# State-space stage: the scan's second input in PSUM, and the banks shared out anew

## Chip, cores and metric

One Trainium2 chip, all 8 cores of its two dies. The batch of 32 images is split into 4 images for each core, and every core runs the same program with no exchange between them. The metric is the device time of the slowest core in microseconds, lower is better.

## What is computed

A tower of eight sublayers over 49 tokens of 128 features for each image, each sublayer followed by a layer norm. The change touches one of them, a bidirectional state-space (Mamba) layer with inner width 256 and 16 states, run once forwards and once backwards over the tokens:

```python
x, z = split(u @ in_w.T)                      # 256 and 256
x = silu(depthwise_conv(x, 4 taps) + conv_b)
dt, Bm, Cm = split(x @ xproj_w.T)             # 32, 16, 16
delta = softplus(dt @ dt_w.T + dt_b)
dA  = exp(delta[..., None] * -exp(A_log))     # (b, l, 256, 16)
dBu = delta[..., None] * Bm[:, :, None, :] * x[..., None]
h_t = dA_t * h_{t-1} + dBu_t                  # for t along the 49 tokens
y_t = sum over the 16 states of h_t * C_t
out = (y + x * D_skip) * silu(z) @ out_w.T
```

## The kernel before, in words

`mamba` (L731) holds features on the 128 partitions and the 196 tokens of a core (4 images of 49) along the free dimension. The 256 inner channels are K = 2 halves of 128. The 16 states are NG = 4 groups of G = 4. A chunk is (direction d, state group g, half k): 16 chunks, numbered c, each a tile of 128 x 784 (4 states x 196 tokens); a group i is the pair of chunks 2i and 2i+1, which share B and C, so there are 8 groups, 0 to 3 forwards and 4 to 7 backwards. Everything is ordered by hand: each engine has its own instruction list, run in order, and waits on semaphores.

For each chunk, in the order in which data flows:

- TensorE, once for a group: `spread_b` (L803) and `spread_c` (L811) spread four rows of B, or of C, over all partitions with four bf16 matmuls of 196 columns. B of group i goes to banks 0 and 1 or 4 and 5 in turn (`b_bank`, L778), C to banks 2 and 3. The spreads of group i+2 are issued after the sums of group i, so they are two groups ahead of their use.
- ScalarE: four `exp` instructions (L908) make the decay `da` of the chunk, after the scan of chunk c-2 has freed the buffer. After the first chunk of a group it copies C of this group, 784 columns, from PSUM to the tile `cs` (L914).
- VectorE: `inputs` (L1000, the instruction of L1008) multiplies B from PSUM by `du` and writes `db`, one of two SBUF tiles; it is issued one chunk ahead. Then the scan (L1031), h = da*h + db, reads `da` and `db`, both SBUF, and writes `hs`, SBUF.
- GpSimd (L928): `hc` = `hs` * `cs`, for all chunks but the last, which VectorE takes (L1038).
- TensorE: `sum_states` (L819) adds the four states of the chunk with the identity, in f32, eight passes, into bank 6 for k = 0 and bank 7 for k = 1, over the four groups of a direction.

`keep(0)` (L1011) is VectorE's reading of the forward sums after the scan of chunk 9; the sums of chunk 8 wait for it, since they start the banks anew. `keep(1)` reads the backward sums at the end, half by half: each half waits for its own bank, does three small instructions (L1017, L1019, L1020), and the output projection takes it (L851). TensorE's list in the loop of L841 to L848 is: sums of (i, 0), spread B of i+2, sums of (i, 1), spread C of i+2. Before this stage come a mixture of experts and its norm, after it the experts stage, whose work is full of matmuls.

Of the kernel before, what the change touches and what calls it, by code (L numbers as in the profile page):

```python
# [11 lines left out]
ALU = mybir.AluOpType  # L12
# [9 lines left out]
TOK = BATCH * NPOS  # L22
# [708 lines left out]
def mamba(core):  # L731
# [13 lines left out]
    def carve(cols):  # L745
        taken[0] += cols
        assert taken[0] <= r1.shape[1]
        return r1[:, taken[0] - cols:taken[0]]
# [4 lines left out]
    da = [[carve(G * TOK).rearrange("p (n x) -> p n x", n=G) for _ in range(2)] for _ in range(2)]  # L753
    db, hs, hc, cs = ([carve(G * TOK).rearrange("p (n x) -> p n x", n=G) for _ in range(2)] for _ in range(4))

    one_e, small, poly, corr = db[0], hs[0], hs[1], hc[0]
    vec = [core.vec(f"ss_vec{d}", 0, 46).rearrange("p (k v) -> p k v", k=K) for d in range(2)]
# [3 lines left out]
    with ExitStack() as ctx:  # L761
# [12 lines left out]
        s_b, s_c, s_ck, s_da, s_db, s_sc, s_hc, s_y, s_out, s_gated, s_y2 = (sem(n) for n in (  # L774
            "b_spread", "c_spread", "c_copied", "decay_ready", "input_ready", "scanned", "read_out", "y_mm", "y_kept", "gated", "out_mm"))
        two = lambda bank: ps[:, bank:bank + 2, 0:K * TOK]
        pair = lambda ap: ap.rearrange("p (b n) x -> p b (n x)", b=2)
        b_bank = lambda i: 4 * (i % 2)  # L778
        chunks = [(d, g, k) for d in range(2) for g in range(NG) for k in range(K)]
# [3 lines left out]
        with nc.Block() as block:  # L783
            @block.tensor
            def _(pe):
# [17 lines left out]
                def spread_b(i):  # L803
                    d, g = groups[i]
                    if i >= 2:
                        pe.wait_ge(s_db, K * (i - 1))
                    for n in range(G):
                        mm = pe.matmul(ps[:, b_bank(i) + n // 2, (n % 2) * TOK:(n % 2 + 1) * TOK], sel[:, G * g + n, :], parts[:, d, :], start=True, stop=True)
                    mm.then_inc(s_b, 1)

                def spread_c(i):  # L811
                    d, g = groups[i]
                    if i:
                        pe.wait_ge(s_ck, i)
                    for n in range(G):
                        mm = pe.matmul(ps[:, 2 + n // 2, (n % 2) * TOK:(n % 2 + 1) * TOK], sel[:, S + G * g + n, :], parts[:, d, :], start=True, stop=True)
                    mm.then_inc(s_c, 1)

                def sum_states(i, k):  # L819
                    d, g = groups[i]  # L820
                    c = K * i + k
                    if g == 0 and d:
                        pe.wait_ge(s_out, k + 1)
                    if c == LAST:
                        pe.wait_ge(s_last_hc, 1)
                    else:
                        pe.wait_ge(s_hc, c + 1)
                    for n in range(G):
                        mm = pe.matmul(ps[:, 6 + k, 0:TOK], core.ident[:, :], hc[c % 2][:, n, :], start=(g == 0 and n == 0),  # L829
                                       stop=(g == NG - 1 and n == G - 1))  # L830
                    mm.then_inc(s_y, 1)
# [4 lines left out]
                spread_b(0)  # L836
                spread_c(0)
                pe.wait_ge(s_dl, 2)
                spread_b(1)
                spread_c(1)  # L840
                for i in range(len(groups)):  # L841
                    more = i + 2 < len(groups)
                    sum_states(i, 0)
                    if more:
                        spread_b(i + 2)
                    sum_states(i, 1)
                    if more:
                        spread_c(i + 2)  # L848
                for k in range(K):
# [6 lines left out]
            def _(act):  # L856
# [42 lines left out]
                next_part(slice(96, D), 2)  # L899
                act.wait_ge(s_neg, 3)  # L900
                for c, (d, g, k) in enumerate(chunks):
                    i = c // K
                    if g == 0 and k == 0:
                        act.wait_ge(s_dl, d + 1)
                    if c >= 2:
                        act.wait_ge(s_sc, c - 1)
                    for n in range(G):
                        act.activation(by_pos(da[d][c % 2][:, n, :])[:, :, body[d]], by_pos(delta[:, K * d + k, :])[:, :, body[d]], ACT.Exp,  # L908
                                       scale=neg_a[:, K * d + k, G * g + n:G * g + n + 1]).then_inc(s_da, 1)
                    if k == 0:  # L910
                        act.wait_ge(s_c, i + 1)
                        if i >= 2:
                            act.wait_ge(s_hc, K * (i - 1))
                        act.copy(pair(cs[i % 2]), two(2)).then_inc(s_ck, 1)  # L914
                n_act(act)

            @block.gpsimd
            def _(pool):
# [4 lines left out]
                for c in range(LAST):  # L923
                    pool.wait_ge(s_ck, c // K + 1)
                    pool.wait_ge(s_sc, c + 1)
                    if c >= 2:
                        pool.wait_ge(s_y, c - 1)
                    pool.tensor_tensor(flat(hc[c % 2]), flat(hs[c % 2]), flat(cs[c // K % 2]), ALU.mult).then_inc(s_hc, 1)  # L928

            @block.vector  # L930
            def _(dve):
# [68 lines left out]
                def inputs(c):  # L1000
# [4 lines left out]
                    if c >= 2:  # L1005
                        dve.wait_ge(s_sc, c - 1)
                    spread_b = two(b_bank(i)).rearrange("p b (n x) -> p b n x", n=2)
                    dve.tensor_tensor(db[c % 2].rearrange("p (b n) x -> p b n x", b=2), spread_b,  # L1008
                                      du[:, K * d + k, :].unsqueeze(1).unsqueeze(1).broadcast_to([D, 2, 2, TOK]), ALU.mult).then_inc(s_db, 1)

                def keep(d):  # L1011
                    for k in range(K):
                        dve.wait_ge(s_y, K * NG * d + K * (NG - 1) + k + 1)
                        if d == 0:
                            dve.scalar_tensor_tensor(y[:, k, :], xc[:, k, :], vec[d][:, k, 6:7], ps[:, 6 + k, 0:TOK], ALU.mult, ALU.add).then_inc(s_out, 1)
                        else:
                            step.link(dve.scalar_tensor_tensor(x[:, k, :], xc[:, K + k, :], vec[d][:, k, 6:7], ps[:, 6 + k, 0:TOK], ALU.mult, ALU.add))  # L1017
                            dve.wait_ge(s_out, k + 1)
# [5 lines left out]
                for c, (d, g, k) in enumerate(chunks):  # L1024
# [4 lines left out]
                    if c >= 2:  # L1029
                        dve.wait_ge(s_hc, c - 1)  # L1030
                    dve.tensor_tensor_scan(flow(flat(hs[c % 2]), d), flow(flat(da[d][c % 2]), d), flow(flat(db[c % 2]), d), 0.0,  # L1031
                                           ALU.mult, ALU.add).then_inc(s_sc, 1)
                    if d and g == 0 and k == K - 1:
                        keep(0)
                dve.wait_ge(s_sc, LAST + 1)
                dve.wait_ge(s_ck, len(groups))
                dve.wait_ge(s_y, LAST - 1)
# [1535 lines left out]
```

## Time and profile before

| | us |
|---|---|
| median of 3 runs | 886.84 |
| lowest and highest run | 882.81, 890.71 |
| profiled execution, span of its slowest core (core 2) | 891.1 |
| profiled execution, spans of all cores | 870.3 to 891.1 |
| state-space loop in it, first scan to last scan's end | 108.97 to 163.24 |

The profiled execution is one run with its own clock history; its record is the span of the slowest core, measured from the first to the last instruction, 0.4 above the highest timed run and 4.3 above the median. Durations below are read from that execution on core 2. DVE is VectorE, ACT ScalarE, POOL GpSimd, PE TensorE; PEclk is TensorE's granted clock as a share of full speed.

### The profile page before, as it was taken

To read this page: it belongs to the slowest core of one execution; us is meant where nothing else is said; L and a number is where in the kernel's file an instruction comes from. 1 tells how busy PE (TensorE), PEld (TensorE's weight loads), DVE (VectorE), ACT (ScalarE), POOL (GpSimd) and SP (SyncE) were. 2 spreads that over 40 slices of the span, in tenths; PEclk is the share of its full clock that TensorE was granted. 3 is DMA by queue.
4 is the path that set the end of the run, shared out by engine and by line. 5 is a ranking of instruction groups with operands and counts; after the bars stand their busy time and mean duration, and the time that the engine had idled before them with its cause. 6 is when DMAs were issued, how large, how long until landed. Compare 5 with 4: busy or idle time off the path is not lost. (4 is left out here: it accounts for less than half of the span.)

```text
span 891.1 us, 14822 instructions; the slowest of 8 cores (870.3 to 891.1 us)
## 1 busy us (share of the span) xinstructions
PE 638.1 (72%) x5729; PEld 464.8 (52%) x5729; DVE 581.5 (65%) x1439; ACT 342.3 (38%) x908; POOL 93.6 (11%) x169
## 2 busy tenths in 40 slices
PE   4795365576999886665656565666599589799777
PEld 2585255465889772222222222222299349798666
DVE  1377799757744528888888888888821455365643
ACT  2234655124657663333333333333333334222233
POOL 0000155211231200000000000000000000630200
PEclk9897589888888878899999999999989798899979
DMA  9990000001132138000000000000099002595200
GB/s 265 334 351 19 0 0 1 0 1 65 49 113 95 48 117 286 1 1 2 1 2 1 2 2 2 1 1 2 1 283 307 0 1 89 120 273 175 64 0 5
DMA packets 13744, 68.66 MB, mean 77 GB/s; under 512 B 1520, under 2 KB 4970, under 8 KB 10474
## 3 DMA queue, kind: packets, MB, share of 16 engines
q1 hardware_dynamic: 13674, 67.72, 23.4%
q8 instruction: 45, 0.74, 0.3%
q14 instruction: 25, 0.20, 0.1%
HBM read 67.56 MB, written 0.15 MB: 76 GB/s over the span
## 5 line engine op out<-in xcount | busy, mean ns | idle before, releaser
L1587 PE MATMUL banks<-region,el_ht 128*32 128x512 f16 x3136 | 194.0, 391 | 121.8 <-DVE el_ht L1642 118.9
L1587 PEld LDWEIGHTS banks<-region,el_ht 128*32 128x32 f16 x3136 | 76.0, 98 | 239.6 <-DVE el_ht L1642 167.8
L1604 ACT ACTIVATE el_z<-el_z,wh_scale 128x96 f32<-128x96 f32 x196 | 64.6, 350 | 180.3 <-DVE el_z L1622 180.3
L1622 DVE TENSOR_REDUCE el_z<-el_zt 128x96 f32<-128x480 f32 x98 | 64.9, 706 | 1.7
L1622 DVE TENSOR_REDUCE el_z<-region 128x96 f32<-128x480 f32 x98 | 64.2, 697 | 0.0
L2183 PE MATMUL banks<-h,region 128*128 128x196 f32 x320 | 60.6, 341 | 1.8 <-DMA region<-in_m_w 1.5
L2183 PEld LDWEIGHTS banks<-h,region 128*128 128x128 f32 x320 | 56.6, 199 | 2.5 <-issue 1.8
L1237 PE MATMUL banks<-region 128*128 128x196 f32 x256 | 55.3, 377 | 0.2 <-ACT region L1348 0.2
L1237 PEld LDWEIGHTS banks<-region 128*128 128x128 f32 x256 | 51.3, 222 | 1.5 <-issue 0.9
L829 PE MATMUL banks<-region,ident 128*128 128x196 f32 x128 | 29.9, 386 | 26.4 <-POOL region L928 22.8
L2244 DVE TENSOR_TENSOR region<-m_sg,banks 128x392 f32<-128x392 f32 x40 | 22.5, 561 | 32.9 <-ACT m_sg L2232 32.9
L2232 ACT ACTIVATE m_sg<-banks 128x392 f32<-128x392 f32 x40 | 19.9, 498 | 62.1 <-PE banks L2183 62.1
L1987 POOL MEMSET region<- 49x16 f32 x2 | 0.2, 122 | 407.2 <-POOLq L1691 407.2
L1348 ACT ACTIVATE region<-banks,wh_bias,wh_scale 128x196 f32<-128x196 f32 x64 | 36.3, 670 | 13.1 <-PE banks L1237 13.1
L829 PEld LDWEIGHTS banks<-region,ident 128*128 128x128 f32 x128 | 25.1, 223 | 30.1 <-POOL region L928 26.2
L1031 DVE TENSOR_TENSOR_SCAN region<-region 128x784 f32<-128x784 f32 x16 | 39.1, 2452 | 0.0
L2192 PE MATMUL banks<-region 128*128 128x196 f32 x160 | 33.1, 343 | 8.2 <-DVE region L2253 8.2
L1614 DVE STREAM_TRANSPOSE region<-banks 128x512 f32<-128x512 f32 x49 | 34.8, 709 | 3.5 <-PE banks L1587 3.5
L1479 DVE SCALAR_TENSOR_TENSOR region<-region,wh_scale 128x768 f16<-128x768 f32 (+1 forms) x32 | 22.6, 747 | 20.4 <-ACT region L1358 20.4
L1614 DVE STREAM_TRANSPOSE el_zt<-banks 128x512 f32<-128x512 f32 x49 | 34.7, 709 | 0.0
L908 ACT ACTIVATE region<-region,ss_neg_a 128x192 f32<-128x192 f32 x64 | 23.9, 446 | 27.6 <-DVE region L1031 25.7
L1606 ACT ACTIVATE el_tc<-el_cell 128x32 f32<-128x32 f32 x98 | 22.6, 231 | 29.8 <-DVE el_cell L1633 29.8
(412 smaller groups left out, 1186.6 us busy)
## 6 DMA issues: line engine op xcount, KB each, us to landing
region<-in_m_w SPq DMA_DIRECT2D x16, 960.0 KB, 12.9
region<-in_moe_w SPq DMA_DIRECT2D x4, 2048.0 KB, 25.0
region<-in_el_wi SPq DMA_DIRECT2D x8, 1024.0 KB, 4.9
region<-in_el_wh SPq DMA_DIRECT2D x4, 2048.0 KB, 31.2
region<-in_eb_w SPq DMA_DIRECT2D x4, 1920.0 KB, 16.7
region<-m_comb SPq DMA_DIRECT2D x16, 392.0 KB
region<-in_ef_w SPq DMA_DIRECT2D x4, 1024.0 KB, 8.7
region<-m_comb SPq DMA_DIRECT2D x16, 98.0 KB
```

Of the source, the lines that this page charges most:

```text
L829: mm = pe.matmul(ps[:, 6 + k, 0:TOK], core.ident[:, :], hc[c % 2][:, n, :], start=(g == 0 and n == 0), stop=(g == NG - 1 and n == G - 1))
L908: act.activation(by_pos(da[d][c % 2][:, n, :])[:, :, body[d]], by_pos(delta[:, K * d + k, :])[:, :, body[d]], ACT.Exp, scale=neg_a[:, K * ...
L1031: dve.tensor_tensor_scan(flow(flat(hs[c % 2]), d), flow(flat(da[d][c % 2]), d), flow(flat(db[c % 2]), d), 0.0, ALU.mult, ALU.add).then_inc ...
L1237: mm = pe.matmul(ps[:, z_bank(u), i * TOK:(i + 1) * TOK], halves(core.lx(d))[:, k, g * D:(g + 1) * D], xs[e % 2][:, k, :], start=(k == 0), ...
L1348: ins = act.activation(zx[:, d, :, at:at + BATCH].rearrange("p n b -> p b n"), by_pos(ps[:, z_bank(u), i * TOK:(i + 1) * TOK]), ACT.Identi ...
L1479: ins = dve.scalar_tensor_tensor(core.wh_parts(c)[:, x, 1, :], core.wh(c)[:, x, :], scale(s), core.wh_parts(c)[:, x, 0, :], ALU.mult, ALU. ...
L1587: mm = pe.matmul(ps[32 * j:32 * j + 32, d, 0:WIDE], ht[d][:, k, 32 * e:32 * e + 32], parts[:, d, k, e, j, :, :], start=(n == 0), stop=(n = ...
L1604: act.activation(z[d][:, gate], z[d][:, gate], ACT.Sigmoid, scale=unscale).then_inc(s_gate[d], 1)
L1614: dve.transpose(zt[d][:, :, 0:PLANES - 1, :].rearrange("p x w r -> p x (w r)"), ps[:, d, 0:WIDE].rearrange("p (x c) -> p x c", c=(PLANES - ...
L1622: dve.tensor_reduce(z[d][:, gate].rearrange("p (x r) -> p x r", r=R), zt[d][:, gate.start // R:gate.stop // R, :, :].rearrange("p x w r -> ...
L2183: mm = pe.matmul(ps[:, bank(p) + j, i * TOK:(i + 1) * TOK], w[:, j, u * D:(u + 1) * D], h[:, :], start=True, stop=True)
L2192: mm = pe.matmul(ps[:, 6, 0:TOK], core.m64(g % M64_SLOTS)[1][:, u, :], hu[:, at:at + TOK], start=False, stop=(p == PAIRS - 1 and i == 1))
```

## The change

The tile `db`, the product B*du, moves from SBUF to PSUM: banks 4 and 5 for even chunks, 6 and 7 for odd ones. VectorE's `inputs` writes it there and the scan reads it there. That leaves four banks for the rest: B has banks 0 and 1 alone (one group at a time, so the spread of group i+1 waits until both products of group i are made), C has bank 2 alone (half a group, two states, at a time), and the sums of both halves share bank 3. TensorE's list becomes: spread B of i+1, spread C of i+1 first half, sums (i, 0), spread C of i+1 second half, sums (i, 1). ScalarE copies C in two halves of 392 columns with `keep_c`, one after each chunk's four exps, for the group after this one. `keep` waits for the sums of both halves. In the diff, groups of unchanged lines are left out.

```diff
@@ -751,9 +751,9 @@
     da = [[carve(G * TOK).rearrange("p (n x) -> p n x", n=G) for _ in range(2)] for _ in range(2)]
-    db, hs, hc, cs = ([carve(G * TOK).rearrange("p (n x) -> p n x", n=G) for _ in range(2)] for _ in range(4))
-
-    one_e, small, poly, corr = db[0], hs[0], hs[1], hc[0]
+    hs, hc, cs = ([carve(G * TOK).rearrange("p (n x) -> p n x", n=G) for _ in range(2)] for _ in range(3))
+
+    one_e, small, poly, corr = cs[1], hs[0], hs[1], hc[0]
     vec = [core.vec(f"ss_vec{d}", 0, 46).rearrange("p (k v) -> p k v", k=K) for d in range(2)]
@@ -773,9 +773,11 @@
             "b_spread", "c_spread", "c_copied", "decay_ready", "input_ready", "scanned", "read_out", "y_mm", "y_kept", "gated", "out_mm"))
+        HG = G // 2
         two = lambda bank: ps[:, bank:bank + 2, 0:K * TOK]
         pair = lambda ap: ap.rearrange("p (b n) x -> p b (n x)", b=2)
-        b_bank = lambda i: 4 * (i % 2)
+        db = [flat(ps[:, b:b + 2, :])[:, 0:G * TOK] for b in (4, 6)]
+        SUMS = 3
         chunks = [(d, g, k) for d in range(2) for g in range(NG) for k in range(K)]
@@ -802,50 +804,49 @@
                     d, g = groups[i]
-                    if i >= 2:
-                        pe.wait_ge(s_db, K * (i - 1))
+                    if i:
+                        pe.wait_ge(s_db, K * i)
                     for n in range(G):
-                        mm = pe.matmul(ps[:, b_bank(i) + n // 2, (n % 2) * TOK:(n % 2 + 1) * TOK], sel[:, G * g + n, :], parts[:, d, :], start=True, stop=True)
+                        mm = pe.matmul(ps[:, n // 2, (n % 2) * TOK:(n % 2 + 1) * TOK], sel[:, G * g + n, :], parts[:, d, :], start=True, stop=True)
                     mm.then_inc(s_b, 1)
 ...
-                def spread_c(i):
+                def spread_c(i, half):
                     d, g = groups[i]
-                    if i:
-                        pe.wait_ge(s_ck, i)
-                    for n in range(G):
-                        mm = pe.matmul(ps[:, 2 + n // 2, (n % 2) * TOK:(n % 2 + 1) * TOK], sel[:, S + G * g + n, :], parts[:, d, :], start=True, stop=True)
+                    if i or half:
+                        pe.wait_ge(s_ck, 2 * i + half)
+                    for n in range(HG):
+                        mm = pe.matmul(ps[:, 2, n * TOK:(n + 1) * TOK], sel[:, S + G * g + HG * half + n, :], parts[:, d, :], start=True, stop=True)
                     mm.then_inc(s_c, 1)
 ...
                     c = K * i + k
-                    if g == 0 and d:
-                        pe.wait_ge(s_out, k + 1)
+                    if g == 0 and d and k == 0:
+                        pe.wait_ge(s_out, K)
                     if c == LAST:
 ...
                     for n in range(G):
-                        mm = pe.matmul(ps[:, 6 + k, 0:TOK], core.ident[:, :], hc[c % 2][:, n, :], start=(g == 0 and n == 0),
-                                       stop=(g == NG - 1 and n == G - 1))
+                        mm = pe.matmul(ps[:, SUMS, k * TOK:(k + 1) * TOK], core.ident[:, :], hc[c % 2][:, n, :], start=(g == 0 and n == 0 and k == 0),
+                                       stop=(g == NG - 1 and n == G - 1 and k == K - 1), skip_group_check=True)
                     mm.then_inc(s_y, 1)
 ...
                 spread_b(0)
-                spread_c(0)
-                pe.wait_ge(s_dl, 2)
-                spread_b(1)
-                spread_c(1)
+                spread_c(0, 0)
+                spread_c(0, 1)
                 for i in range(len(groups)):
-                    more = i + 2 < len(groups)
+                    more = i + 1 < len(groups)
+                    if more:
+                        spread_b(i + 1)
+                        spread_c(i + 1, 0)
                     sum_states(i, 0)
                     if more:
-                        spread_b(i + 2)
+                        spread_c(i + 1, 1)
                     sum_states(i, 1)
-                    if more:
-                        spread_c(i + 2)
                 for k in range(K):
@@ -898,6 +899,13 @@
                 act.wait_ge(s_neg, 3)
+
+                def keep_c(i, half):
+                    act.wait_ge(s_c, 2 * i + half + 1)
+                    if i >= 2 and half == 0:
+                        act.wait_ge(s_hc, K * (i - 1))
+                    act.copy(flat(cs[i % 2][:, HG * half:HG * half + HG, :]), ps[:, 2, 0:HG * TOK]).then_inc(s_ck, 1)
+
                 for c, (d, g, k) in enumerate(chunks):
@@ -907,11 +915,11 @@
                                        scale=neg_a[:, K * d + k, G * g + n:G * g + n + 1]).then_inc(s_da, 1)
-                    if k == 0:
-                        act.wait_ge(s_c, i + 1)
-                        if i >= 2:
-                            act.wait_ge(s_hc, K * (i - 1))
-                        act.copy(pair(cs[i % 2]), two(2)).then_inc(s_ck, 1)
+                    if c == 0:
+                        keep_c(0, 0)
+                        keep_c(0, 1)
+                    if i + 1 < len(groups):
+                        keep_c(i + 1, k)
                 n_act(act)
@@ -921,7 +929,7 @@
                 for c in range(LAST):
-                    pool.wait_ge(s_ck, c // K + 1)
+                    pool.wait_ge(s_ck, 2 * (c // K) + 2)
                     pool.wait_ge(s_sc, c + 1)
@@ -1004,17 +1012,18 @@
                         dve.wait_ge(s_sc, c - 1)
-                    spread_b = two(b_bank(i)).rearrange("p b (n x) -> p b n x", n=2)
-                    dve.tensor_tensor(db[c % 2].rearrange("p (b n) x -> p b n x", b=2), spread_b,
+                    spread_b = two(0).rearrange("p b (n x) -> p b n x", n=2)
+                    dve.tensor_tensor(db[c % 2].rearrange("p (b n x) -> p b n x", b=2, n=2), spread_b,
                                       du[:, K * d + k, :].unsqueeze(1).unsqueeze(1).broadcast_to([D, 2, 2, TOK]), ALU.mult).then_inc(s_db, 1)
 ...
                 def keep(d):
+                    dve.wait_ge(s_y, K * NG * (d + 1))
                     for k in range(K):
-                        dve.wait_ge(s_y, K * NG * d + K * (NG - 1) + k + 1)
+                        summed = ps[:, SUMS, k * TOK:(k + 1) * TOK]
                         if d == 0:
-                            dve.scalar_tensor_tensor(y[:, k, :], xc[:, k, :], vec[d][:, k, 6:7], ps[:, 6 + k, 0:TOK], ALU.mult, ALU.add).then_inc(s_out, 1)
+                            dve.scalar_tensor_tensor(y[:, k, :], xc[:, k, :], vec[d][:, k, 6:7], summed, ALU.mult, ALU.add).then_inc(s_out, 1)
                         else:
-                            step.link(dve.scalar_tensor_tensor(x[:, k, :], xc[:, K + k, :], vec[d][:, k, 6:7], ps[:, 6 + k, 0:TOK], ALU.mult, ALU.add))
+                            step.link(dve.scalar_tensor_tensor(x[:, k, :], xc[:, K + k, :], vec[d][:, k, 6:7], summed, ALU.mult, ALU.add))
                             dve.wait_ge(s_out, k + 1)
@@ -1028,12 +1037,12 @@
                         dve.wait_ge(s_hc, c - 1)
-                    dve.tensor_tensor_scan(flow(flat(hs[c % 2]), d), flow(flat(da[d][c % 2]), d), flow(flat(db[c % 2]), d), 0.0,
+                    dve.tensor_tensor_scan(flow(flat(hs[c % 2]), d), flow(flat(da[d][c % 2]), d), flow(db[c % 2], d), 0.0,
                                            ALU.mult, ALU.add).then_inc(s_sc, 1)
 ...
                 dve.wait_ge(s_sc, LAST + 1)
-                dve.wait_ge(s_ck, len(groups))
+                dve.wait_ge(s_ck, 2 * len(groups))
                 dve.wait_ge(s_y, LAST - 1)
```

## Rows read from the trace of the kernel before

**Rows 1.** span and clock of each core, the slowest one
```profile
core 2: 891.1 us, clock 0.897
```

**Rows 2.** busy us (count) of PE, PEld, DVE, ACT, POOL, then PEclk, DMA, GB/s
```profile
105.00:165.00 60.00, 31.36 (x169) 26.53 (x169) 57.74 (x39) 28.23 (x69) 30.06 (x16) 0.87 0.00 1
```

**Rows 3.** waits from 105 to 165 us: total us, times, longest
```profile
ACT region L908 <- DVE region L1031: 25.7, 14, 3.5
```

**Rows 4.** the scan, and the product: duration in ns, min/median/max
```profile
L1031 DVE TENSOR_TENSOR_SCAN region<-region x16: 1760/2601/2617, 109.0 to 161.5; 128x784 f32<-128x784 f32 x16
...
L1008 DVE TENSOR_TENSOR region<-banks,region x16: 960/975/976, 107.2 to 158.1; 128x784 f32<-128x784 f32 x16
```

**Rows 5.** timeline of one chunk at full clock (start us, us)
```profile
126.31 2.61 DVE L1031 TENSOR_TENSOR_SCAN region<-region 128x784 f32<-128x784 f32 x1
...
127.33 1.59 PE L829 MATMUL banks<-region,ident 128*128 128x196 f32 x8 [1.70 <-POOL region L928]
...
128.76 0.50 PE L808 MATMUL banks<-ss_parts,ss_sel 128*128 128x196 bf16 x4
128.95 1.50 ACT L908 ACTIVATE region<-region,ss_neg_a 128x192 f32<-128x192 f32 x4 [1.44 <-DVE region L1031]
129.05 0.98 DVE L1008 TENSOR_TENSOR region<-banks,region 128x784 f32<-128x784 f32 x1
129.05 1.84 POOL L928 TENSOR_TENSOR region<-region 128x784 f32<-128x784 f32 x1 [1.78 <-PE banks L829]
129.94 2.60 DVE L1031 TENSOR_TENSOR_SCAN region<-region 128x784 f32<-128x784 f32 x1
...
130.95 1.59 PE L829 MATMUL banks<-region,ident 128*128 128x196 f32 x8 [1.70 <-POOL region L928]
```

**Rows 6.** PE timeline at the beginning of the loop, half clock
```profile
112.80 2.98 PE L829 MATMUL banks<-region,ident 128*128 128x196 f32 x8 [4.09 <-POOL region L928]
115.57 0.86 PE L808 MATMUL banks<-ss_parts,ss_sel 128*128 128x196 bf16 x4
```

**Rows 7.** timeline: start of the loop, change of direction, end of the loop
```profile
107.20 1.85 DVE L1008 TENSOR_TENSOR region<-banks,region 128x784 f32<-128x784 f32 x2
...
111.78 2.61 DVE L1031 TENSOR_TENSOR_SCAN region<-region 128x784 f32<-128x784 f32 x1
...
143.35 0.72 DVE L1015 SCALAR_TENSOR_TENSOR ss_y<-region,small,banks 128x196 f32<-128x196 f32 x2
...
143.79 2.42 PE L829 MATMUL banks<-region,ident 128*128 128x196 f32 x8 [3.65 <-DVE ss_y L1015]
...
158.96 4.28 DVE L1031 TENSOR_TENSOR_SCAN region<-region 128x784 f32<-128x784 f32 x2
...
161.70 3.18 POOL L928 TENSOR_TENSOR region<-region 128x784 f32<-128x784 f32 x1 [1.78 <-issue]
163.28 2.42 DVE L1038 TENSOR_TENSOR region<-region 128x784 f32<-128x784 f32 x1
...
164.93 4.56 PE L829 MATMUL banks<-region,ident 128*128 128x196 f32 x16 [3.37 <-POOL region L928]
168.01 0.42 DVE L1017 SCALAR_TENSOR_TENSOR region<-region,small,banks 128x196 f32<-128x196 f32 x1 [2.31 <-PE banks L829]
...
169.53 0.42 DVE L1017 SCALAR_TENSOR_TENSOR region<-region,small,banks 128x196 f32<-128x196 f32 x1 [0.30 <-PE banks L829]
...
170.37 0.36 DVE L1020 TENSOR_TENSOR ss_y<-ss_y,region 128x196 f32<-128x196 f32 x1
```

**Rows 8.** ACT reading banks: 392 columns, and 784
```profile
L2232 ACT ACTIVATE m_sg<-banks x40: 497/498/500, 741.9 to 821.5; 128x392 f32<-128x392 f32 x40
...
L914 ACT COPY region<-banks x8: 791/792/813, 105.1 to 155.7; 128x784 f32<-128x784 f32 x8
```

**Rows 9.** clock (third value from the end) of short stretches
```profile
117.00:119.00 2.00, 1.67 (x12) 1.37 (x10) 1.87 (x2) 0.93 (x3) 0.83 (x1) 0.98 0.00 0
...
145.00:147.00 2.00, 2.00 (x9) 1.79 (x9) 2.00 (x1) 0.00 (x0) 0.41 (x1) 0.50 0.00 0
```

## Prediction

> **What bounds the kernel now.** I read the spans of the cores first [rows 1]: core 2 sets the time with 891.1 us, and every core has the same program, so what one core's loop gains or loses the slowest gains or loses too. Then the busy times by stretch [rows 2]: in the 60 us of the state-space loop VectorE is busy 57.74, PE 31.36, ACT 28.23, POOL 30.06, and no DMA runs. VectorE is the bound. The waits say the same from the other side: ACT spent 25.7 us waiting for scans [rows 3].
>
> The timeline of one chunk gives the pace [rows 5]: scans start at 126.31 and 129.94, 3.63 us apart, 7.26 for a group of two. In it the scan takes 2.60, the next product starts 0.13 after it, and the next scan 0.89 after that. The reader should see what the other engines do from the scan's end at 128.92: POOL starts 0.13 later for 1.84, PE starts 0.06 after POOL, and 1.70 of PE's time is idle. ACT's exps start 0.03 after the scan, and since B and C were spread two groups earlier, nobody waits for them.
>
> **The scan itself: removed, 0.82 for each.** The scan's shortest time is 1760 ns, its median 2601 [rows 4]. The short ones are those that no POOL instruction overlaps: the two at 158.96 take 4.28 together [rows 7], hence 2.6 and 1.76 less a little overlap. The scan of 129.94 starts while POOL's product (129.05 to 130.89) runs: 0.95 of overlap, 0.82 of extra time. At the end it is the other way round: POOL starts at 161.70 under the last scan and takes 3.18 instead of 1.84. VectorE's product, which reads PSUM and one SBUF tile, runs under POOL's product from 129.05 and takes 0.98, against 0.960 to 0.976 everywhere. So an instruction with two SBUF inputs is held, one with an input in PSUM is not, and the new scan has `db` in PSUM. I take 1.78 for it, between 1.76 and, if it were held as now, 2.60. The Trainium skill (SBUF — State Buffer, "Who interferes with whom") says the same: an instruction of VectorE with at most one SBUF input does not contend with GpSimd. By that rule and VectorE's pace alone the loop would shrink; that is the first rival.
>
> The product now writes PSUM. No row shows VectorE writing there; nearest is its own 0.98. Nothing is late for it (the next scan waits for exps, below), so I count 0, up to 0.1 for each scan if PSUM is slower to either.
>
> **What the new order ties together.** PE's list now has spread B of i+1, then the first half of C of i+1, behind the sums of chunk 2i-1. ACT's list has the copy of that half-C between the exps of chunk 2i and those of chunk 2i+1. Before, that copy stood after exps too, but its C was long there. Now it is fresh, and the exps queued behind it wait although they need nothing of it. VectorE's scan of 2i+1 waits for the exps, POOL's product for the scan. This closes a ring, once for each group, from the end of scan 2i-1 to the end of scan 2i+1 [rows 5, 8]:
>
> POOL picks up 0.13, its product 1.84, PE picks up 0.06; sums and spread B 1.93 (127.33 to 129.26); half of a spread, two of four matmuls, 0.17 (a spread after sums adds 0.34: 1.93 less 1.59); ACT picks up 0.06; the half copy 0.50 (L2232 reads 392 columns of PSUM in 498 ns; half of L914's 791 would be 0.40, but a fixed part stays); four exps 1.50; VectorE picks up 0.13; scan 1.78. Sum 8.10, against 7.26: **+0.84 for each group at full clock.** The ring through the other half has no spread B and takes 0.34 less, 7.76, also over 7.26. VectorE needs only 2 x (0.89 + 1.78 + 0.13) = 5.60 and idles some 2.5 us in a group. B in one pair of banks adds nothing of its own: its spread stands in the ring anyway.
>
> At half clock the row at the loop's beginning has sums and spread B from 112.80 to 116.43, 3.63 [rows 6], 1.70 over the 1.93, and the half spread adds 0.17: **+1.87 more for each group**, where before the half clock cost nothing, as PE was off the path.
>
> **The sum at full clock.**
> - Start: the products of chunks 0 and 1 end at 109.05 [rows 7]; spread B 0.86 and half C 0.42 at half clock, pick-ups, copy 0.50, exps 1.50: scan 1 at 112.6 instead of 111.78, +0.8.
> - Scan 1 to scan 13: six rings, 6 x 0.84 = +5.0.
> - Change of direction: the sums of chunk 8 wait until VectorE has read both forward sums after scan 9 (0.78 in two instructions [rows 7]), and the second half of C, its copy and the exps of chunk 10 stand behind them. From the end of scan 9: 0.83, sums and half C 1.76, ACT 0.06 and 0.50, exps 1.50, 0.13, scan 10 1.78, then 0.13 and 0.89 for the product of 12, which stands before scan 11, and scan 11 1.78: 9.36 instead of 8.10, +1.3.
> - End of the loop: no copy follows in the last group, so scans 14 and 15 come back to back: scan 15 ends about 6.2 after scan 13; before it was 5.3 (163.24 less 157.93, the end of the scan before the row at 158.96 by 0.13 and 0.89): +0.9.
> - Tail: PE's last sums start 1.69 after the last scan now (164.93 less 163.24), because POOL and the last scan block one another; then 0.3: -1.4. But `keep` waits for both halves: the first half's three instructions, 168.01 to 169.2, lay under PE's sums and now stand ahead of the second's (169.53 to 170.73): +1.2.
>
> Total +7.8.
>
> **The clock.** The rows show half speed (0.50) at the loop's start, a rise by 117 to 119 (0.98) after PE had worked without a gap from 112.80, and a fall to 0.50 at 145 to 147 after PE had been idle for 3.65 [rows 6, 7, 9]; with gaps of 1.70 in 3.63 it stayed full [rows 5]. Now PE has 4.2 us of work in 8.10, in gaps of about 2, and an idle stretch of almost 5 at the change of direction. At half clock it has about 7.2 in 9.97, less unbroken work than came before the rise. I take half of the six rings at half clock, 3 x 1.87 = +5.6, and +0.9 for the change of direction: **+14.3**. The bounds are one ring and the change (+10.6) and everything at half clock (+7.8 + 6 x 1.87 + 1.7 + 1.3 = +22). The Trainium skill (TensorE: Matmul & The Clock Gate, "A second HAM failure mode") tells of a matmul kernel whose clock swings between its two levels since it cycles through PSUM banks and idles between groups; the new order makes that of this loop, and no row here shows it yet.
>
> Against the profiled execution: 891.1 + 14.3 = 905.4. That one lies 4.3 above the median of the runs, 886.84, from which the forecast starts: 886.84 + 14.3 = **901**. The stages after this one do not change, and no transfer lies in this one.
>
> **Rivals.**
> 1. VectorE's pace decides, the exps are ready. For it: the 0.82 is real, ACT has 25.7 us of waiting to spare. Against: the ring, which follows from the lists. It would take 15 x (3.63 - 2.80) = 12.4 off, 1.4 at the tail, and add 1.2: 874. Chance 0.07.
> 2. The ring decides, but PE stays at full clock nearly throughout, as in rows 5: +7.8, 894.6, within 1%. Against: PE idles more than before. Chance 0.15.
> 3. The scan from PSUM is held by POOL all the same, or is slower: 0.82 more in each of seven rings, +5.7 on the forecast, 907. Against: the product's 0.98; and in the new pace POOL is mostly done before the next scan starts, which makes holding rare. Chance 0.08.
> 4. The clock stays at half through the whole loop: the upper bound above, +22, 909. Against: the unbroken work at half clock is 4 us and more at a time, which before came ahead of a rise. Chance 0.12.
>
> The forecast has 0.58. About 1% (8.9 us) is what a measurement of this kernel can tell from no change. Faster by more: rival 1, 0.07. Within: rival 2 and the forecast's lower edge, 0.17. Slower: the rest of the forecast with rivals 3 and 4, 0.76. The range 889 to 909 leaves out rival 1 and what of rivals 3 and 4 lies above their price; its low end is rival 2 less the 4 us by which the runs of before lie to either side of their median.
>
> **What would show it.** Right: scans of 1.76 to 1.80; a gap in VectorE of 1 to 1.5 us before each scan, ended by ACT's exps; ACT waiting for PE before the half copies, twice in a group; scans of a group pair 8.1 apart at full clock and about 10 at half; last scan ending 8 to 15 us later relative to the first; PE's stretches at 0.50 inside the loop. Wrong: scan to scan 2.8 throughout (rival 1), scans of 2.6 (rival 3), no wait of ACT for PE.

## The result, and the profile after

The changed kernel takes 896.3 us (median of 4 runs, 895.9 to 896.91) against 884.96 for the kernel before (median of 4). The ratio is 1.0127, 95% interval 1.008 to 1.0174: 11.3 us slower, and by the interval 7 to 15. The forecast was 14.3 us slower. Of the 4.7 us between the forecast's 901 and the 896.3, 1.9 are its base: it started from 886.84, the median of three runs, and the fourth brought that to 884.96.

The profiled execution is a run of 896.27 us; its slowest core is now core 5, with a span of 894.5 us, where core 2 had 891.1 [rows 1]. In some runs the cores of a die show a lower clock and take longer; where too few runs of a set were free of that, it has no interval, and its loop is read instead. Every stage outside the loop is the same work, so the loop is compared by its own times.

The scan's view on core 5 (duration in ns as min/median/max; below it who ended VectorE's idle time ahead of it, us and times):

```profile
L1040 DVE TENSOR_TENSOR_SCAN region<-region,banks x16: 1760/1787/1787, 111.8 to 176.1; 128x784 f32<-128x784 f32 x16
...
  ACT region L916: 16.1, 10
```

The hold by POOL is gone, as forecast: no scan takes over 1.79 us, where the median was 2601 ns [rows 4]. And yet the 16 scans, which started within 52.5 us (109.0 to 161.5), now start within 64.3 us (111.8 to 176.1). On all eight cores it is 63.8 to 64.4 us; before it was 52.5 on each.

The waits of core 5 from 105 to 175 (total us, times, longest), and the busy times of the loop as one stretch (PE, PEld for its weight loads, DVE, ACT, POOL, then the clock, DMA and GB/s):

```profile
ACT region L907 <- PE banks L818: 39.1, 14, 5.9
...
DVE region L1040 <- ACT region L916: 16.1, 10, 3.2
...
DVE banks L1016 <- PE banks L810: 0.8, 1, 0.8
```

```profile
112.00:178.00 66.00, 38.70 (x168) 32.84 (x168) 42.48 (x33) 27.60 (x74) 27.48 (x15) 0.76 0.00 0
```

Before, ACT waited for the scan [rows 3], and VectorE, busy 57.74 of 60 us [rows 2], waited for ACT nowhere. Now it is the reverse: ACT waits for the spread of C in 14 copies, and ten scans wait for the exps. VectorE is busy 42.48 of 66 us. It lost its role as the bound, and the saved scan time turned into idle time.

One ring at full clock, from scan 3 to scan 5, to be read beside rows 5 (start us, us, then idle time and releaser in brackets):

```profile
123.71 1.78 DVE L1040 TENSOR_TENSOR_SCAN region<-region,banks 128x784 f32<-128x784 f32 x1
...
125.62 1.84 POOL L936 TENSOR_TENSOR region<-region 128x784 f32<-128x784 f32 x1 [0.96 <-issue]
...
127.52 1.59 PE L831 MATMUL banks<-region,ident 128*128 128x196 f32 x8 [1.04 <-POOL region L936]
...
128.95 0.50 PE L810 MATMUL banks<-ss_parts,ss_sel 128*128 128x196 bf16 x4
...
129.29 0.33 PE L818 MATMUL banks<-ss_parts,ss_sel 128*128 128x196 bf16 x2
129.66 0.49 ACT L907 COPY region<-banks 128x392 f32<-128x392 f32 x1 [1.27 <-PE banks L818]
130.04 1.49 ACT L916 ACTIVATE region<-region,ss_neg_a 128x192 f32<-128x192 f32 x4
...
131.61 1.79 DVE L1040 TENSOR_TENSOR_SCAN region<-region,banks 128x784 f32<-128x784 f32 x1 [0.23 <-ACT region L916]
```

The reader should follow the chain: scan 3 ends at 125.49, POOL's product at 127.46, PE's sums begin at 127.52 and the first half of C is there at 129.62, ACT copies it at 129.66 and only then begins the exps of chunk 5, and the scan starts 0.08 after the last exp. Scan to scan it is 7.90 us, against 7.26 for two chunks before.

PE's clock in the loop (third value from the end), and two rows of PE's sums with the idle time ahead of them:

```profile
128.00:132.00 4.00, 1.62 (x13) 1.32 (x11) 3.16 (x3) 2.26 (x7) 1.60 (x1) 1.00 0.00 0
132.00:136.00 4.00, 2.77 (x12) 2.21 (x13) 2.38 (x2) 1.48 (x5) 2.08 (x2) 0.69 0.00 0
136.00:140.00 4.00, 3.38 (x14) 2.78 (x12) 2.69 (x2) 0.98 (x4) 1.60 (x1) 0.50 0.00 0
...
144.00:148.00 4.00, 2.10 (x14) 1.80 (x14) 2.19 (x3) 2.17 (x7) 1.63 (x2) 1.00 0.02 4
```

```profile
124.72 1.59 PE L831 MATMUL banks<-region,ident 128*128 128x196 f32 x8 [3.26 <-POOL region L936]
...
132.29 1.86 PE L831 MATMUL banks<-region,ident 128*128 128x196 f32 x8 [2.68 <-POOL region L936]
```

The clock was full from 120 to 132, fell to half (1.2 GHz) within 132 to 136, stayed there to 140 and was back for 144 to 148. Right ahead of the fall PE had idled 2.68 us in one piece. But the length of that piece alone does not tell: a piece of 3.26, ahead of the sums at 124.72, had left the clock full, and those sums took their 1.59. Before the change, pieces of 1.70 left it at full speed [rows 5]. Scans 5 and 7 (131.61 and 141.38), in the stretch of the fall, are 9.77 us apart.

The change of direction and the end of the loop, against rows 7:

```profile
149.30 1.79 DVE L1040 TENSOR_TENSOR_SCAN region<-region,banks 128x784 f32<-128x784 f32 x1 [0.44 <-ACT region L916]
151.00 0.72 DVE L1024 SCALAR_TENSOR_TENSOR ss_y<-region,small,banks 128x196 f32<-128x196 f32 x2
...
151.78 2.98 PE L831 MATMUL banks<-region,ident 128*128 128x196 f32 x8 [4.48 <-DVE ss_y L1024]
...
157.08 1.79 DVE L1040 TENSOR_TENSOR_SCAN region<-region,banks 128x784 f32<-128x784 f32 x1 [4.47 <-issue]
```

```profile
174.38 3.46 DVE L1040 TENSOR_TENSOR_SCAN region<-region,banks 128x784 f32<-128x784 f32 x2 [2.47 <-ACT region L916]
176.30 1.84 POOL L936 TENSOR_TENSOR region<-region 128x784 f32<-128x784 f32 x1 [3.54 <-DVE region L1040]
177.88 1.09 DVE L1047 TENSOR_TENSOR region<-region 128x784 f32<-128x784 f32 x1
...
178.19 4.42 PE L831 MATMUL banks<-region,ident 128*128 128x196 f32 x16 [3.00 <-POOL region L936]
182.72 0.42 DVE L1026 SCALAR_TENSOR_TENSOR region<-region,small,banks 128x196 f32<-128x196 f32 x1 [3.75 <-PE banks L831]
...
183.85 0.41 DVE L1026 SCALAR_TENSOR_TENSOR region<-region,small,banks 128x196 f32<-128x196 f32 x1
...
185.75 0.36 DVE L1051 TENSOR_TENSOR res<-banks,h 128x196 f32<-128x196 f32 x1 [0.69 <-PE banks L852]
```

Scan 9 starts at 149.30, VectorE reads both forward sums at 151.00, PE only then takes up the sums of chunk 8, at half clock, and scan 10 starts at 157.08: 4.5 us of VectorE idle. At the end, the sums begin 0.35 after the last scan's end (1.69 before), and the six small instructions of the two halves now stand in a row after the last sum (182.72 to 185.05), where the first three lay under the sums.

### The profile page after: what moved, and what is told of

It reads as the page before. It is cut to its first block and busy times, and to the rows that moved or that the text cites. A ratio compares the mean times of both kernels' runs of the same rounds, so it can differ in the third digit from the quotient of the medians.

```text
span 894.5 us, 14829 instructions; the slowest of 8 cores (882.8 to 894.5 us)
## 1 busy us (share of the span) xinstructions
PE 630.4 (70%) x5729; PEld 461.3 (52%) x5729; DVE 569.2 (64%) x1439; ACT 340.3 (38%) x916; POOL 93.1 (10%) x169
## 5 line engine op out<-in xcount | busy, mean ns | idle before, releaser
L1596 PE MATMUL banks<-region,el_ht 128*32 128x512 f16 x3136 | 188.7, 383 | 126.8 <-DVE el_ht L1651 124.0
L1613 ACT ACTIVATE el_z<-el_z,wh_scale 128x96 f32<-128x96 f32 x196 | 64.3, 348 | 180.4 <-DVE el_z L1631 180.4
L1631 DVE TENSOR_REDUCE el_z<-region 128x96 f32<-128x480 f32 x98 | 64.2, 697 | 0.0
L831 PE MATMUL banks<-region,ident 128*128 128x196 f32 x128 | 36.8, 452 | 27.5 <-POOL region L936 23.0
L1246 PE MATMUL banks<-region 128*128 128x196 f32 x256 | 47.2, 333 | 0.7 <-ACT region L1357 0.6
L831 PEld LDWEIGHTS banks<-region,ident 128*128 128x128 f32 x128 | 30.9, 266 | 31.6 <-POOL region L936 26.8
L1246 PEld LDWEIGHTS banks<-region 128*128 128x128 f32 x256 | 42.3, 190 | 3.1 <-issue 1.5
L2241 ACT ACTIVATE m_sg<-banks 128x392 f32<-128x392 f32 x40 | 19.9, 497 | 59.5 <-PE banks L2192 59.5
L1040 DVE TENSOR_TENSOR_SCAN region<-region,banks 128x784 f32<-128x784 f32 x16 | 28.4, 1783 | 20.7 <-ACT region L916 16.1
L2201 PE MATMUL banks<-region 128*128 128x196 f32 x160 | 32.8, 342 | 3.9 <-DVE region L2262 3.9
L696 ACT ACTIVATE moe_hid<-banks,small 128x196 f32<-128x196 f32 x64 | 22.3, 424 | 32.4 <-PE banks L653 32.4
```

Of the source, the lines that this page charges most:

```text
L831: mm = pe.matmul(ps[:, SUMS, k * TOK:(k + 1) * TOK], core.ident[:, :], hc[c % 2][:, n, :], start=(g == 0 and n == 0 and k == 0), stop=(g = ...
L1246: mm = pe.matmul(ps[:, z_bank(u), i * TOK:(i + 1) * TOK], halves(core.lx(d))[:, k, g * D:(g + 1) * D], xs[e % 2][:, k, :], start=(k == 0), ...
L1596: mm = pe.matmul(ps[32 * j:32 * j + 32, d, 0:WIDE], ht[d][:, k, 32 * e:32 * e + 32], parts[:, d, k, e, j, :, :], start=(n == 0), stop=(n = ...
L1613: act.activation(z[d][:, gate], z[d][:, gate], ACT.Sigmoid, scale=unscale).then_inc(s_gate[d], 1)
L1631: dve.tensor_reduce(z[d][:, gate].rearrange("p (x r) -> p x r", r=R), zt[d][:, gate.start // R:gate.stop // R, :, :].rearrange("p x w r -> ...
L2201: mm = pe.matmul(ps[:, 6, 0:TOK], core.m64(g % M64_SLOTS)[1][:, u, :], hu[:, at:at + TOK], start=False, stop=(p == PAIRS - 1 and i == 1))
```

## The experiments

All are edits of the changed kernel. "Loop" is the time from the first to the last scan's start in the profiled execution, the middle of the eight cores: 52.5 us before, 64.3 after the change. In most of the runs its spread over the cores is under 2.5 us, in e2_pe, e9_pe_again and e10_copy2 about 4, so small differences of it are to be read with that in mind. The sets ran on different chips, and each ratio is against the kernel before on the same chip.

**The copies of C one chunk later (e1_act, e8_act_again, e11_act_third).** Only ScalarE's list is changed.

```diff
-                    if i + 1 < len(groups):
-                        keep_c(i + 1, k)
+                    if c and (c + 1) // K < len(groups):
+                        keep_c((c + 1) // K, (c + 1) % K)
```

> The changed kernel with one edit in ScalarE's list: each half copy of C stands one chunk later, behind the exps that it used to hold up. Theory (the ring through the copy of C): the exps no longer wait for PE, the ring of 8 us opens, and the next ring is the one through the spread of B: POOL 0.13 + 1.84, PE 0.06 + 1.93, VectorE 0.06 + 0.89, scan 1.78 = 6.7 for a group at full clock, 8.4 at half. So 0.99 to 1.005 of the kernel before, 8 to 12 us under the changed kernel; scans in the loop wait for the product and PE, not for ACT. Rival (the single pair of banks for B is the cause): nothing changes, ratio 1.013. Rival (the scan from PSUM is slower by itself): nothing changes.

Loop 53.9, 10.4 under the changed kernel. The runs gave no interval, so it was timed again.

> The copies of C one chunk later, as in e1_act, timed again. Theory: its loop was 53.9 us from the first to the last scan's start, 1.4 over the kernel before and 10.4 under the changed one, and the tail is as in the change, so 0.998 to 1.004 of the kernel before. Rival (the loss of the change lies in the spread of B): as the changed kernel, 1.013.

No interval either; loops of 51.7 to 54.0.

> The copies of C one chunk later once more, since e1_act and e8_act_again left no ratio. Theory: 0.998 to 1.005 of the kernel before. Rival (the loss lies elsewhere than in the ring through the copies): 1.013.

1.0009 (0.9971 to 1.0047), loops of 51.5 to 53.9. One instruction moved in one list takes back the loss; the ring through the copy is its cause, and the rivals (B's single banks, PSUM operands) fall as the main one. What then binds is the ring that was named as the next, through the spread of B, in e1_act on core 7:

```profile
126.83 0.86 PE L810 MATMUL banks<-ss_parts,ss_sel 128*128 128x196 bf16 x4
...
127.73 0.98 DVE L1016 TENSOR_TENSOR banks<-banks,region 128x784 f32<-128x784 f32 x1 [2.17 <-PE banks L810]
...
128.05 0.49 ACT L907 COPY region<-banks 128x392 f32<-128x392 f32 x1 [3.76 <-PE banks L818]
...
128.62 1.78 DVE L1040 TENSOR_TENSOR_SCAN region<-region,banks 128x784 f32<-128x784 f32 x1
```

The product waits 2.17 us for PE's spread of B (0.86, at half clock here), one of six such waits of 1.2 to 2.8 us on this core, while ACT's copy and exps no longer stand between PE and the next scan.

**The spread of B earlier (e2_pe, e9_pe_again).** Only TensorE's list is changed.

```diff
+                spread_b(1)
                 for i in range(len(groups)):
                     more = i + 1 < len(groups)
                     if more:
-                        spread_b(i + 1)
                         spread_c(i + 1, 0)
                     sum_states(i, 0)
                     if more:
                         spread_c(i + 1, 1)
+                    if i + 2 < len(groups):
+                        spread_b(i + 2)
                     sum_states(i, 1)
```

> The changed kernel with one edit in TensorE's list: the spread of B for a group is issued before the second sums of two groups earlier, not after them; ScalarE's list is as in the change. Theory (the ring through the copy of C): the spread of B leaves the ring, but the sums, the half of C, its copy and the exps stay in it, so at most 0.34 for a group is won: 1.009 to 1.013 of the kernel before. Rival (the spread of B behind the sums is the cause): 6.7 or less for a group, ratio under 1.0.

Loop 62.6 to 63.2 on six cores, over 66 on two; the runs gave no interval.

> The spread of B earlier in TensorE's list, as in e2_pe, timed again. Theory: its loop was 62.8 us on most cores and over 66 on two, against 64.3 with the change, so 1.008 to 1.016 of the kernel before. Rival: under 1.0.

1.0144 (1.0088 to 1.02), on a chip where the kernel before took 907.54; loops of 62.8 to 63.6 on five cores, over 66 on three. In the whole time this edit wins nothing: while the copy of C holds the exps, B is not what is late. The rival, a ratio under 1.0, falls. The two groups of cores differ in the clock: in e2_pe core 1 (loop 66.6) is at 0.50 from 124 to 128, where core 5 (62.7) is at 1.00.

**Both edits (e3_both, e12_both_again).**

> Both edits at once. Theory: no ring is longer than VectorE's own work, 0.89 + 1.78 + 0.13 = 2.80 for a chunk, 5.6 for a group; against 3.63 for a chunk before, some 12 us less in the loop, less 1.2 for the end that reads both halves after the last sums, plus 1.4 at the tail: 0.985 to 0.992 of the kernel before. VectorE has no idle time in the loop but at the change of direction. Rival (PSUM operands or bank sharing cost something of their own): stays above 0.995.

0.9894 (0.9846 to 0.9943): 876.47 us. Loop 44.4, 8.1 under the kernel before and 19.9 under the change. Scans of core 0:

```profile
124.80 1.78 DVE L1042 TENSOR_TENSOR_SCAN region<-region,banks 128x784 f32<-128x784 f32 x1
124.80 0.48 ACT L909 COPY region<-banks 128x392 f32<-128x392 f32 x1 [1.44 <-PE banks L818]
...
126.71 0.98 DVE L1018 TENSOR_TENSOR banks<-banks,region 128x784 f32<-128x784 f32 x1
126.71 1.84 POOL L938 TENSOR_TENSOR region<-region 128x784 f32<-128x784 f32 x1 [0.96 <-DVE region L1042]
...
127.60 1.77 DVE L1042 TENSOR_TENSOR_SCAN region<-region,banks 128x784 f32<-128x784 f32 x1
...
127.99 1.49 ACT L918 ACTIVATE region<-region,ss_neg_a 128x192 f32<-128x192 f32 x4
...
129.51 0.98 DVE L1018 TENSOR_TENSOR banks<-banks,region 128x784 f32<-128x784 f32 x1
...
130.40 1.78 DVE L1042 TENSOR_TENSOR_SCAN region<-region,banks 128x784 f32<-128x784 f32 x1
```

Scan to scan 2.80, VectorE without a gap in this stretch, POOL's product (126.71 to 128.55) beside the scan of 127.60 without holding it. In the whole loop of this core VectorE idles 3.2 us, 2.3 of them around the change of direction. This is the first rival's pace, come true once both rings are open: faster than both kernels.

> Both edits again, to narrow the interval of e3_both (0.9894, 0.9846 to 0.9943). Theory: the loop 8.1 us shorter than before, the tail 0.3 shorter: 0.988 to 0.992.

No interval, so the gain was not narrowed; the loops of 42.9 to 44.5 are those of e3_both, and the spans, 867.6 to 875.3 on another chip, lie 4 to 5 us above its 862.4 to 871.5. The expected 0.3 for the tail was too little: in e3_both the stage's result comes 6.1 after the last scan's end, 2.0 less than before (rows below).

**Both edits, with the product in SBUF (e4_both_sbuf).** PSUM's banks 4 to 7 stand empty.

```diff
-        db = [flat(ps[:, b:b + 2, :])[:, 0:G * TOK] for b in (4, 6)]
+        db = [carve(G * TOK) for _ in range(2)]
```

> Both edits, and the product B*du back in two SBUF tiles, all else (bank layout, half copies) as changed. It prices the scan's hold by POOL alone, without a ring: theory: scans of 2.6 again, 3.63 for a chunk, so 0.82 x 14 = 11 us over the run with both edits and in PSUM, ratio 0.998 to 1.006. Rival (what is won with both edits comes from the order of the lists, not from PSUM): no slower than that run.

1.0009 (0.9975 to 1.0042), loop 53.1. Against e3_both the only difference is where the product lies:

```profile
L1042 DVE TENSOR_TENSOR_SCAN region<-region x16: 1757/2602/2615, 111.6 to 164.7; 128x784 f32<-128x784 f32 x16
```

So PSUM for the scan's input is worth 8.7 us of loop. e3_both has 2.4 us beyond 15 x 2.80: on core 0 scans 2 and 3 are 3.51 apart, and scans 8 to 11, around the change of direction, 3.16, 3.21 and 4.56. e4_both_sbuf has 1.4 less than 15 x 3.63: on core 2 its first scan and the last are not held and those around the change of direction take 2.1 to 2.2. More lies in the tail. The last scans and the stage's result, e3_both on core 0 and then e4_both_sbuf on core 2:

```profile
154.51 1.79 DVE L1042 TENSOR_TENSOR_SCAN region<-region,banks 128x784 f32<-128x784 f32 x1 [0.19 <-ACT region L918]
...
162.41 0.36 DVE L1053 TENSOR_TENSOR res<-banks,h 128x196 f32<-128x196 f32 x1 [0.69 <-PE banks L854]
```

```profile
162.18 4.28 DVE L1042 TENSOR_TENSOR_SCAN region<-region 128x784 f32<-128x784 f32 x2
...
175.58 0.36 DVE L1053 TENSOR_TENSOR res<-banks,h 128x196 f32<-128x196 f32 x1 [0.69 <-PE banks L854]
```

From the last scan's end to the result it is 6.11 with the product in PSUM and 9.12 with it in SBUF (8.2 to 10.4 on four cores). Loop and tail together give 11 to 12 us, near the 11 expected, and by the ratios the two runs are 10 us apart. With the product in SBUF, the new layout and both lists bring nothing over the kernel before.

**The change, with the product in SBUF (e5_sbuf).** The same diff on the changed kernel.

> The changed kernel with the product B*du back in two SBUF tiles; both lists and the bank layout as in the change. Theory: in the slow ring POOL is mostly done before the next scan starts, so the scan is rarely held; 1.012 to 1.02 of the kernel before, at most 4 us over the changed kernel. Rival (the scan in PSUM brings its 0.8 for each chunk in the changed kernel too, and the loss from the order is larger by that): 11 us over the changed kernel, ratio 1.025.

1.0155 (1.0073 to 1.0237), loop 65.4:

```profile
L1040 DVE TENSOR_TENSOR_SCAN region<-region x16: 1767/1792/2601, 110.5 to 176.0; 128x784 f32<-128x784 f32 x16
```

The median scan is 1792 ns though it reads SBUF twice: in the slow ring POOL is done before most scans start. The same edit costs 8.7 us of loop with open rings and about 1 in the changed kernel, where the loops of e5_sbuf spread over 64.2 to 66.3.

**VectorE's product made twice (e6_double).** It computes each product once more into spare tiles.

```diff
+                    dve.tensor_tensor(extra[c % 2].rearrange("p (b n x) -> p b n x", b=2, n=2), spread_b,
+                                      du[:, K * d + k, :].unsqueeze(1).unsqueeze(1).broadcast_to([D, 2, 2, TOK]), ALU.mult)
```

> The changed kernel with VectorE's product made twice, the first time into spare SBUF tiles: 0.9 more of VectorE's work for each of 16 chunks, 14 us in all. Theory: VectorE idles in the ring, so most of it is hidden: 1.013 to 1.02. Rival (VectorE paces the changed loop): 14 us more, ratio 1.029.

1.0177 (1.0093 to 1.0261), loop 66.7, so the rival's 14 us falls. Of 14 us of added work (0.89 before each product begins, below) 2.4 show in the loop:

```profile
122.87 0.97 DVE L1017 TENSOR_TENSOR region<-banks,region 128x784 f32<-128x784 f32 x1
123.76 0.97 DVE L1019 TENSOR_TENSOR banks<-banks,region 128x784 f32<-128x784 f32 x1
124.64 1.78 DVE L1043 TENSOR_TENSOR_SCAN region<-region,banks 128x784 f32<-128x784 f32 x1
```

**The half copy made twice (e10_copy2).** A second `act.copy` of the same 392 columns goes to a spare tile.

> The changed kernel with each half copy of C made twice, the first time into a spare tile: about 0.4 more of ScalarE's work between the spread and the exps, 16 times, 6.4 us in all. Theory: each group's ring holds one of its two copies, so 7 x 0.4 = 2.8, and up to 1 us more at the start and the change of direction: the loop goes from 64.3 to 67 or 68, ratio 1.016 to 1.019. Rival (ScalarE has idle time to spare, 340 of 894 us busy, so it is hidden): no change. Rival (all copies count): 6.4 us more.

1.0151 (1.0098 to 1.0205), on the chip where the kernel before took 907.54; loops of 66.1 to 66.8 on six cores, 69.5 and 70.4 on two. The middle, 66.5, is 2.2 over the change. That is below the 67 expected but far from 0 and from 6.4: it counts about once for a group. The ratio alone, with an interval that overlaps the changed kernel's, would not show it. ACT's rows show the step, 0.38 from copy to copy and 0.38 from copy to exps:

```profile
125.20 0.49 ACT L908 COPY region<-banks 128x392 f32<-128x392 f32 x1 [2.97 <-PE banks L819]
125.58 0.49 ACT L909 COPY region<-banks 128x392 f32<-128x392 f32 x1
125.96 1.49 ACT L918 ACTIVATE region<-region,ss_neg_a 128x192 f32<-128x192 f32 x4
```

**Matmuls without use in PE's gaps (e7_fill).** They write columns that nobody reads.

```diff
                         spread_c(i + 1, 0)
+                        if i != NG:
+                            for _ in range(24):
+                                pe.matmul(ps[:, SUMS, 392:512], sel[:, 0, :], parts[:, 0, 0:120], start=False, stop=False, skip_group_check=True)
```

> The changed kernel with 24 small matmuls (120 columns, bf16, into unread columns of the sums' bank) in TensorE's longest gap of each group but the one at the change of direction. They compute nothing that is used and keep the engine busy. Theory (part of the loss is the clock): the loop runs at full clock but for its start and the change of direction, the groups that took 8.6 to 9.8 us come to 8, and 2 to 4 us come off the changed kernel: 1.008 to 1.011. Rival (the clock costs nothing here): the same or slower than the changed kernel.

1.0085 (1.0039 to 1.0131), loop 60.5 (60.3 to 61.6), 3.8 under the change though PE does more. By the two ratios it is about 3.7 us under the change, but their intervals overlap; the loop is what tells. Core 5 in the stretch where the changed kernel ran at half clock:

```profile
132.00:136.00 4.00, 2.17 (x16) 1.80 (x15) 2.79 (x3) 1.87 (x5) 1.84 (x1) 1.00 0.00 0
136.00:140.00 4.00, 3.38 (x40) 3.00 (x37) 2.83 (x3) 1.88 (x5) 1.85 (x1) 1.00 0.00 0
```

```profile
130.53 1.79 DVE L1043 TENSOR_TENSOR_SCAN region<-region,banks 128x784 f32<-128x784 f32 x1 [0.70 <-ACT region L919]
...
138.45 1.79 DVE L1043 TENSOR_TENSOR_SCAN region<-region,banks 128x784 f32<-128x784 f32 x1 [1.03 <-ACT region L919]
```

With the gap filled the clock stays full here, and scans 5 and 7 are 7.92 us apart instead of 9.77; scans 1 to 3 and 3 to 5 are 7.92 and 7.91. So about a third of the loop's 11.8 us is the clock, and more of it is in the change of direction, which was left unfilled and ran at half clock (0.50 from 144 to 152). Most of the rest is the length of the path, by the terms below.

## Why the prediction was right, and by how much it missed

The mechanism was the one forecast: the exps behind the copy of C, in a ring that runs over PE. It was opened at its copy (e1_act), made longer there (e10_copy2), and its clock was kept full (e7_fill); its sums, its product on POOL and its exps were only read from rows. The size was 3 us too high (14.3 for 11.3; in the loop and tail of the two traces 11.5: 111.78 to 185.75 against 108.97 to 171.43). The 11.3 lies about as near to rival 2's 7.8 as to 14.3, and the runs' interval holds both, so the whole time alone does not decide between them. The traces do, by the half clock inside the loop. By its steps:

- The scan at 1.78: 1.76 to 1.79. The product's writing to PSUM: 0.98 as before, as forecast.
- "8.10 for each group at full clock": measured 7.90. The half copy was put at 0.50 from its duration, but the exps start 0.38 after the copy starts, as neighbours on ACT overlap; the pick-ups of ACT and VectorE were 0.07 too dear. Over six rings 1.2 us too much.
- "Half of the six rings at half clock, +5.6": the trace has 8.61, 7.90, 9.77, 7.92 and 8.89 for the rings without the change of direction, 3.6 over 7.90 in all. A ring with PE's part at half clock costs 1.87, as worked out (9.77), but there was only one. This was the term with the least behind it, and it missed by 2.0. In the 8.61 and the 8.89 the path is another than forecast: scans 3 and 13 start right behind VectorE's product, without waiting for exps, and what was late was the scan before them, behind the other half's copy.
- The change of direction: 10.83 from scan 9 to scan 11, 2.9 over a ring, against 1.3 + 0.9. Too low by 0.7, with the first sums at half clock.
- Start +0.8 and end of the loop +0.9: here the sum has a slip. The start is counted to the start of scan 1, the end from the end of scan 13, and scan 1, itself 0.82 shorter, lies between. Counted by ends, the forecast's own figures give 0 for the start (112.6 + 1.78, against 114.39 before) and +7.0 at full clock in place of +7.8. Measured by ends, the start is -0.3 (5.11 from the start of scan 0 to the end of scan 1, before 5.42) and the end +1.7 (7.04 from the end of scan 13 to that of scan 15, before 5.3, forecast 6.2; in e7_fill 6.10, so the rest here is half clock). It was luck that the slip of 0.8 and the 0.8 missing at the end cancel.
- Tail -0.2: measured -0.3 (8.19 from the last scan's end to the stage's result, now 7.91).
- The sign "a gap in VectorE of 1 to 1.5 us before each scan" was too regular: ten scans waited for exps, between 0.23 and 3.2 us.
- Rival 1 (VectorE's pace) was refused for the right reason: e3_both shows its 2.80, only with both rings open. Its price was too high all the same: 12.4 off the loop, where e3_both has 8.1. It counted 15 intervals of 3.63 (54.5), where the loop of before was 52.5, and nothing for the change of direction.
- Rival 2 (+7.8 with a full clock) is near what e7_fill gave: 8.0 of loop. That is partly chance, as the 7.8 holds the slip and the 8.0 a change of direction at half clock.
- Rival 3 fell by the scan's rows, and e5_sbuf shows that in this ring it would have cost about 1 us of loop, not 5.7: a price that counted a hold where there is nearly no overlap.
- Rival 4 (half clock throughout) fell by the 1.00 of 120 to 132 and 144 to 148.

The rule of the Trainium skill (SBUF — State Buffer, "Who interferes with whom"), that an instruction of VectorE with at most one SBUF input does not contend with GpSimd, holds in these traces: 1.77 for the scan beside a running product of POOL in e3_both, with one input in SBUF, and 2.60 in e4_both_sbuf, with two. The clock's swing between two levels that the Trainium skill (TensorE: Matmul & The Clock Gate, "A second HAM failure mode") describes for another matmul kernel is in this trace too, at 1.00 and 0.50 (2.4 and 1.2 GHz).

## What to carry to other kernels

Here a gain on the bound engine was lost in the lists of the others. Before such a change, walk them once around: write down for each wait what is queued behind it, and look for a path that comes back to its own start. Giving a buffer away shortens how far a producer may run ahead; here C, which had been two groups early, came just in time, and an instruction that needed nothing of it stood behind its copy. When the buffers are needed, reorder the lists first: with two instructions moved, the same layout is 1.1% faster than the kernel before (0.5 to 1.5% by its interval).

## What was not expected of the hardware

The clock fell after an idle piece of 2.68 us, though a piece of 3.26, 8 us earlier on the same core, had left it full; the rows of before had a fall after 3.65 and none with pieces of 1.70. So no single gap's length foretold it. And 1.4 us of matmuls that compute nothing, put into such a gap in six of the groups, made the loop 3.8 us shorter. Neighbouring instructions on ACT start 0.38 us apart where each lasts 0.49, so a short one costs less in a chain than its own row says.
